# Two attention layers in one kernel: a ring of three key stacks, and a new order of start and side work in the fused second block

### What does this kernel compute?

```python
# layer 0
x = layer_norm(hidden, ln1_w, ln1_b)
q, k, v = x @ q_w + q_b, ctx @ k_w + k_b, ctx @ v_w + v_b         # 16 heads of 16
attn = softmax(where(mask, q @ k.T * scale, lowest))
hidden = (attn @ v) @ cproj_w + cproj_b + hidden
y = gelu(layer_norm(hidden, ln2_w, ln2_b) @ fc_w + fc_b) @ proj_w + proj_b
out0 = hidden + y
# layer 1
q, k, v = out0 @ Wq + bq, ctx @ Wk + bk, ctx @ Wv + bv            # 32 heads of 8, 8 key heads
attn = softmax(q @ k.T * scale + amask)
x = (attn @ v) @ Wo + bo + out0
result = (x - mean) * rsqrt(var + eps) * gamma + beta
```

### What does the change do?

- In the first block the stacks form a ring of three buffers in place of four. A load waits for the scoring of the unit three before.
- In the fused block one middle stage runs in front, in place of two; the second is spread over the slots of the first units, as the later ones are.
- The weights are loaded in three groups (middle, MLP, last) with a semaphore each, waited for where they are first used; constants of the stacks are issued behind the first two groups. The loads of SyncE are reordered, and some of the first stores and stack loads are issued by ScalarE.
- The positions of projections, transposes, middle and last stages in the 32 slots are new.
- GpSimd's order of residual, mask and key work is new.

```diff
-        stack_k = [sb(f"stack_k{i}", [128, HU, LKP], BF16) for i in range(4)]
-        stack_q = [sb(f"stack_q{i}", [128, HU, LQ], BF16) for i in range(4)]
+        stack_k = [sb(f"stack_k{i}", [128, HU, LKP], BF16) for i in range(3)]
+        stack_q = [sb(f"stack_q{i}", [128, HU, LQ], BF16) for i in range(3)]
...
-            return STACK * (UPI // 4 * i + w // 4 + 1)
+            return STACK * ((UPI * i + w) // 3 + 1)
+
+        def ring(i, w):
+            return (UPI * i + w) % 3
...
-                wait(sp, s_scored, SLOTS * (UPI * i + w - 3), apart=True)
+                wait(sp, s_scored, SLOTS * (UPI * i + w - 2), apart=True)
...
-    KV_AT = ({0: 0, 3: 1, 7: 2}, {1: 0, 3: 1, 5: 2})
-    T_AT = ({11: 0, 12: 1, 14: 2}, {6: 0, 7: 1, 10: 2})
-    MID = {"sums": 1, "o_t": 4, "cproj": 9, "y_t": 13, "fc0": 18, "fc1": 20, "proj": 25, "x_t": 28, "q": 30}
-    MID_FIRST = {"sums": 1, "o_t": 2, "cproj": 3, "y_t": 6, "fc0": 7, "fc1": 8, "proj": 12, "x_t": 13, "q": 14}
-    LAST = {"sums": 5, "o_t": 8, "oproj": 15}
+    KV_AT = {0: 0, 1: 1, 2: 2, 21: 0, 23: 1, 24: 2}
+    KV_FIRST = {1: (0, 0), 3: (0, 1), 5: (0, 2), 11: (1, 0), 15: (1, 1), 16: (1, 2)}
+    T_AT = {5: 0, 9: 1, 10: 2, 27: 0, 28: 1, 30: 2}
+    T_FIRST = {18: 0, 19: 1, 20: 2}
+    MID = {"sums": -13, "o_t": -10, "cproj": -7, "y_t": -3, "fc0": 6, "fc1": 8, "proj": 13, "x_t": 15, "q": 17}
+    MID_FIRST = {"sums": 0, "o_t": 2, "cproj": 4, "y_t": 6, "fc0": 7, "fc1": 8, "proj": 12, "x_t": 13, "q": 14}
+    LAST = {"sums": 3, "o_t": 7, "oproj": 11}
...
-            if p < 0:
-                return tuple(m for m in range(2) if MID_FIRST[stage] + 15 * m == at)
-            return (p + 2,) if MID[stage] == at and p + 2 < PAIRS else ()
+            ahead, when = (2, MID[stage] + 32) if MID[stage] < 0 else (1, MID[stage])
+            first = (0,) if p < 0 and MID_FIRST[stage] == at else ()
+            return first + ((p + ahead,) if when == at and 1 <= p + ahead < PAIRS else ())
...
             for dst, src in mid_weights:
                 act.dma_start(dst, src).then_inc(s_mid_w, 16)
+            for dst, src in mlp_weights:
+                act.dma_start(dst, src).then_inc(s_mlp_w, 16)
...
+            for dst, src in last_weights:
+                act.dma_start(dst, src).then_inc(s_last_w, 16)
             act.wait_ge(s_weights, 16 * len(weights))
             act.wait_ge(s_mid_w, 16 * len(mid_weights))
```

More of the change, by code:

```diff
@@ L151, in attention0 @@
         s_ctx = [sem(f"ctx_loaded{i}") for i in range(2)]
-        s_stack = [sem(f"stack_loaded{i}") for i in range(4)]
+        s_stack = [sem(f"stack_loaded{i}") for i in range(3)]
         s_ot = [sem(f"o_t_stored{i}") for i in range(2)]
@@ L188, in attention0 @@
                          (wq_sb[:], wq.rearrange("(k p) n -> p k n", p=128))]
-        MEMSETS = 14
+        MEMSETS = 12
         q_rows = q_stack.rearrange("u (d r) h t -> u r d h t", r=6)
@@ L212, in load_stack @@
             def load_stack(i, w):
-                s, u, n = w % 4, w % 2, PB * i + w // 2
+                s, u, n = ring(i, w), w % 2, PB * i + w // 2
                 if u == 0:
@@ L237, in _ @@
             sp.wait_ge(s_init, MEMSETS)
-            sp.wait_ge(s_ones, 64)
+            sp.wait_ge(s_ones, 48)
             def body(i):
@@ L259, in _ @@
         def _(pool):
-            for x in range(4):
+            for x in range(3):
                 nc.gpsimd.memset(stack_k[x][:, :, LK:LKP], 0.0).then_inc(s_init, 1)
@@ L272, in split_chunk @@
                     w = 2 * b + n // 3
-                    wait(pool, s_stack[(w - 2) % 4], stack_count(i, w - 2), apart=True)
+                    wait(pool, s_stack[ring(i, w - 2)], stack_count(i, w - 2), apart=True)
                 wait(pool, s_kd, c + 1, apart=True)
@@ L287, in body @@
                     wait(pool, s_ctx[b % 2], 32 * (PB // 2 * i + b // 2 + 2), apart=True)
-                    wait(pool, s_stack[(2 * b + 1) % 4], stack_count(i, 2 * b + 1), apart=True)
+                    wait(pool, s_stack[ring(i, 2 * b + 1)], stack_count(i, 2 * b + 1), apart=True)
                     nc.gpsimd.tensor_scalar(bias_row[b % 2][:], kmask_sb[b % 2][0:1, :], -1.0, BIG,
@@ L346, in body @@
                             act.wait_ge(s_mt, UPI * i + v + 2)
-                            nc.scalar.copy(stack_q[(v + 1) % 4][96:100].rearrange("p (a h) q -> p a h q", h=2),
+                            nc.scalar.copy(stack_q[ring(i, v + 1)][96:100].rearrange("p (a h) q -> p a h q", h=2),
                                            ex[0][96:100, :].rearrange("p (a h q) -> p a h q", a=4, h=2)[:, :, :, 0:LQ]
@@ L475, in max_scores @@
             def max_scores(i, w, pair):
-                s = w % 4
+                s = ring(i, w)
                 if pair == 0:
@@ L487, in exp_scores @@
             def exp_scores(i, v, slot):
-                s = v % 4
+                s = ring(i, v)
                 keys = slice(slot * KP, (slot + 1) * KP)
@@ L693, in fused1 @@
         s_weights, s_mid_w = sem("weights_loaded"), sem("middle_weights_loaded")
+        s_mlp_w, s_last_w = sem("mlp_weights_loaded"), sem("last_weights_loaded")
         s_init, s_base, s_rows, s_identb = sem("init_done"), sem("base_set"), sem("constant_rows_loaded"), sem("identb_done")
@@ L731, in middles, with projections, transposes @@
         def middles(p, stage, at):
-            if p < 0:
-                return tuple(m for m in range(2) if MID_FIRST[stage] + 15 * m == at)
-            return (p + 2,) if MID[stage] == at and p + 2 < PAIRS else ()
+            ahead, when = (2, MID[stage] + 32) if MID[stage] < 0 else (1, MID[stage])
+            first = (0,) if p < 0 and MID_FIRST[stage] == at else ()
+            return first + ((p + ahead,) if when == at and 1 <= p + ahead < PAIRS else ())
+        def projections(b, at):
+            if b < 0:
+                return (KV_FIRST[at],) if at in KV_FIRST else ()
+            return ((b + 2, KV_AT[at]),) if at in KV_AT and b + 2 < B else ()
+        def transposes(b, at):
+            if b < 0:
+                return ((0, T_FIRST[at]),) if at in T_FIRST else ()
+            return ((b + 1, T_AT[at]),) if at in T_AT and b + 1 < B else ()
         def lasts(p, stage, at):
@@ L745, in fused1 @@
                    (w_sb[:, :, 1, :], d["wv"].rearrange("(k p) n -> p k n", p=128)),
-                   (bkv[0:64, :], d["bk"][:]), (ident[:], d["ident"][:]), (i2[:], d["i2"][:])]
+                   (bkv[0:64, :], d["bk"][:]), (ident[:], d["ident"][:])]
         mid_weights = [(gather0[:], d["gather0"][:]), (bv0[:], d["bv0"][:]),
                        (wc[:], d["wc"].rearrange("(k p) n -> p k n", p=128)), (bc[:], row(d["bc"], D)),
-                       (lw[:], d["lw"][:]), (lb[:], d["lb"][:]), (bp[:], row(d["bp"], D)), (bf[:], d["bf"][:]),
+                       (lw[:], d["lw"][:]), (lb[:], d["lb"][:])]
@@ L750, in fused1 @@
+        mlp_weights = [(bp[:], row(d["bp"], D)), (bf[:], d["bf"][:]),
                        (wf[:], d["wf"].rearrange("(k p) n -> p k n", p=128)),
                        (wp[:], d["wp"].rearrange("(k p) n -> p k n", p=128)), (bq[:], d["bq"][:]),
-                       (wq[:], d["wq"].rearrange("(k p) n -> p k n", p=128)), (gather1[:], d["gather1"][:]),
-                       (bv1[:], d["bv1"][:]), (wo[:], d["wo"].rearrange("(k p) n -> p k n", p=128)),
-                       (bo[:], row(d["bo"], D)), (ga[:], row(d["gamma"], D)), (be[:], row(d["beta"], D))]
+                       (wq[:], d["wq"].rearrange("(k p) n -> p k n", p=128)), (i2[:], d["i2"][:])]
@@ L755, in fused1, with store_queries @@
+        last_weights = [(gather1[:], d["gather1"][:]), (bv1[:], d["bv1"][:]),
+                        (wo[:], d["wo"].rearrange("(k p) n -> p k n", p=128)), (bo[:], row(d["bo"], D)),
+                        (ga[:], row(d["gamma"], D)), (be[:], row(d["beta"], D))]
         MEMSETS, BASES = 11, 7
         q_rows = d["q_stack"]
+        def store_queries(eng, p, tiles):
+            x = p % 2
+            eng.wait_ge(s_qs, p + 1)
+            for m in tiles:
+                for r in range(6):
+                    eng.dma_start(q_rows[m, :, r, :, p * S:(p + 1) * S],
+                                  q_parts[x][:, Q_PART[r], m, :]).then_inc(s_qst[x], 16)
@@ L757, in fused1, with load_keys @@
+        def load_keys(eng, w, groups):
+            s, u, n = w % 4, w % UB, w // UB
+            eng.wait_ge(s_kp, 8 * (n + 1))
+            wait(eng, s_scored, SLOTS * (w - 3))
+            for g in groups:
+                first = PROD[g].start
+                for r in range(6):
+                    eng.dma_start(stack_k[s][first + r:first + 48:6, g, 0:LK],
+                                  k_parts[n % 2][16 * u + g:16 * u + 16:2, K_PART[r], :]).then_inc(s_stack[s], 16)
         block = ctx.enter_context(nc.Block())
@@ L771, in load_middle @@
                 sp.dma_start(x_in[x][0:S], d["x"][p * S:(p + 1) * S, :]).then_inc(s_in[x], 16)
[L773 to L779, removed]
             def store_out(p):
```

(66 more changed lines are left out.)

### What did one profiled run look like?

The page is one execution under the profiler, slowest core; times in us unless marked ns, Lnnn a source line. Parts: engine busy times, 40 slices in busy tenths (PEclk is TensorE's granted clock), DMA queues, the critical chain, the costliest instruction groups (busy, mean ns, idle before and its releaser), DMA issues.

```text
span 3274.3 us, 106480 instructions
## 1 busy us (share of the span) xinstructions
PE 3060.4 (93%) x43936; PEld 1924.9 (59%) x43936; DVE 2138.1 (65%) x5540; ACT 1541.3 (47%) x3537; POOL 1521.4 (46%) x1442
## 2 busy tenths in 40 slices
PE   5999999999999999946999999999999999999998
PEld 2566656666666666623566666666666666666655
DVE  3555555555555554424777887788778887888785
ACT  0333333333333333321655565555555555565555
POOL 3555555555554554406335463545254535453540
PEclk9999999999999999967999999999999999999999
DMA  7767767777777777642333333333333333333331
GB/s 152 168 150 169 170 159 160 167 162 164 168 170 157 171 170 164 128 121 55 99 90 105 97 103 96 105 93 103 94 106 93 106 92 106 96 106 97 94 77 34
DMA packets 325226, 402.31 MB, mean 123 GB/s; under 512 B 214940, under 2 KB 227996, under 8 KB 324744
## 3 DMA queue, kind: packets, MB, share of 16 engines
q1 hardware_dynamic: 302112, 387.36, 48.8%
q10 hardware_dynamic: 22632, 8.16, 1.4%
HBM read 149.98 MB, written 16.52 MB: 51 GB/s over the span
## 4 chain that ended last, share of the span: by engine, by line
PE 41%; DVE 12%; SPq 1%; issue 1%; ACTq 1%; DMA 0%; ACT 0%; POOL 0%; DVEq 0%
PE a_pv L1286 8%; DVE a_mx L1075 8%; PE a_ex L1261 8%; PE a_mx L1245 7%; PE a_ex L1264 7%; PE a_pj L1298 5%; PE a_pj L1328 3%; PE a_pj L1335 2%; PE a_pj L1316 1%; DVE a_pair_max L1075 1%; DVE a_act_t L1133 1%; PE a_ex L1273 1%; ACTq L945 1%; DVE a_square L1121 1%; PE a_pj L1308 1%
## 5 line engine op out<-in xcount | busy, mean ns | idle before, releaser
L1075 DVE CUSTOM_DVE_ANT_0 a_mx<-a_mx,a_mask_f 128x500 f32<-128x500 f32 x1536 | 1000.4, 708 | 326.3 <-PE a_mx L1245 324.5
L962 ACT ACTIVATE a_probs<-a_ex 128x448 f32<-128x448 f32 x1536 | 724.4, 545 | 488.1 <-PE a_ex L1264 486.6
L447 DVE TENSOR_REDUCE a_neg_max<-a_mx 128x1 f32<-128x1500 f32 x256 | 440.3, 1720 | 426.0 <-PE a_mx L482 426.0
L1264 PE MATMUL a_ex<-a_stack_q,a_stack_k 112*128 112x224 bf16 (+1 forms) x3072 | 551.6, 260 | 0.0
L1261 PE MATMUL a_ex<-a_i,a_stack_m 120*128 120x448 bf16 x1536 | 548.0, 357 | 0.0
L343 ACT ACTIVATE a_probs<-a_ex 128x448 f32<-128x448 f32 x768 | 362.9, 549 | 383.2 <-PE a_ex L494 383.2
L860 POOL TENSOR_SCALAR a_mask_f<-a_mask_f 128x1500 f32<-128x1500 f32 x32 | 127.8, 3994 | 697.4 <-DMA a_mask_f<-in_amask 676.6
L536 PE MATMUL a_pj<-a_w_sb,a_ctxt 128*128 128x256 f32 (+1 forms) x1536 | 391.7, 398 | 11.2 <-issue 7.2
L275 POOL CAST a_k_parts<-a_k 128x512 bf16<-128x512 f32 (+1 forms) x192 | 115.1, 599 | 597.8 <-DVE a_k L425 597.8
L1264 PEld LDWEIGHTS a_ex<-a_stack_q,a_stack_k 112*128 112x128 bf16 (+1 forms) x3072 | 302.0, 98 | 144.6 <-issue 1.3
L553 PE MATMUL a_pj<-a_ctxt,a_w_sb 128*128 128x512 f32 (+1 forms) x768 | 376.4, 613 | 9.9 <-DVE a_k L425 8.6
(11 more groups left out here) (133 smaller groups left out, 3838.2 us busy)
## 6 DMA issues: line engine op xcount, KB each, us to landing
a_stack_k<-a_k_parts SPq DMA_DIRECT2D x384, 375.0 KB
a_ctxt<-in_ctx_t SPq DMA_DIRECT2D x64, 1500.0 KB, 6.5
a_stack_k<-a_mask_p SPq DMA_DIRECT2D x256, 164.1 KB
a_stack_k<-a_k_parts SPq DMA_DIRECT2D x1536, 23.4 KB
a_mask_f<-in_amask SPq DMA_DIRECT2D x64, 328.1 KB
q_stack<-a_q_parts SPq DMA_DIRECT2D x378, 28.0 KB, 2.0
a_kmask<-in_kmask SPq DMA_DIRECT2D x32, 187.5 KB, 7.5
a_stack_q<-q_stack SPq DMA_DIRECT2D x64, 84.0 KB
```

What stands on the lines that cost most here:

```text
L447: nc.vector.tensor_reduce(neg_max[w % 2][:, pair:pair + 1], mx[:, :, 0:CH], AX.XY, ALU.max, negate=True).then_inc(s_mxd, 1)
L962: nc.scalar.activation(probs[t % NP][:], ex[slot % 3][:, 0:COLS], ACT.Exp).then_inc(s_exp, 1)
L1075: nc.vector.tensor_tensor_reduce(out=mx[j][:, 0:CH], in0=mx[j][:, 0:CH], in1=mask_f[x][:, c * CH:(c + 1) * CH], scale=1.0, scalar=-3.40282 ...
L1264: mm = nc.tensor.matmul(dst[:, g * 4 * LQ:(g + 1) * 4 * LQ], stack_k[s][0:ROWS_EXP[g], g, keys], stack_q[s][0:ROWS_EXP[g], 4 * g:4 * g + 4 ...
```

### What were the times without the change?

| | |
|---|---|
| time, median of 3 | 3265.12 us (3259.46 to 3274.89) |
| the profiled execution: time, span | 3276.05 us, 3274.3 us |
| PE busy | 3060.4 us (93%) |
| DVE busy | 2138.1 us (65%) |
| ACT busy | 1541.3 us (47%) |
| POOL busy | 1521.4 us (46%) |
| 120 to 800 us (first block): PE busy, DMA share, GB/s | 655.76 us, 0.73, 163 |
| 1430 to 1460 us (fused block starts): PE busy, granted clock | 5.51 us, 0.56 |
| 1460 to 1540 us: PE busy, granted clock | 50.19 us, 0.69 to 0.70 |
| 2000 to 2600 us (fused block, steady): PE, DVE busy | 586.18 us, 479.06 us |

### What did the forecast say?

It took the fused block's start as bound by latency and its steady part by TensorE, with VectorE in between. 3265 − 32 (front) − 22 (positions), with 0 for the ring, gave 3211 us, range 3160 to 3275.

### Did it help?

The edit cost 0.87% of the run time.

The changed kernel takes 3296.17 us (median of 6, 3282.29 to 3305.7) against 3264.2 us of the kernel before on the same chip. The ratio is 1.0087, with a 95% interval of 1.0069 to 1.0106: it is slower by 0.9%.

What follows compares the result with a forecast made beforehand.

Steps and rivals of the forecast that it cites:

- Shorter front of the fused block: Fused block's start, bound by latency: earlier weights and a second middle stage spread over running units, about 32 us less.
- 16 that come back in the units: Fused block's steady part: the spread second stage's TensorE pieces give back perhaps 16 us of the 41 saved in front.
- 13 for the earlier weights: Fused block's start: only six weight transfers stand ahead of the first middle stage, so its gate falls about 13 us.
- 41 for the second stage: Fused block's start: the second middle stage is spread over units already running, taking another 41 us off the front.
- 6 for a load: Fused block's start: the first stack still has to be loaded behind the queries, some 6 us.
- Ring of three in the first block: First block: the second stack load goes out nearly a unit (21.3 us) later and just fits its window, 0 us.
- New positions in the fused block: Slots without PV: nearly all get a TensorE event and the query split moves beside PV, 22 us less over 15 pairs.
- The forecast of 1.5 us for each pair: Fused block's steady part: the new positions save 1.5 us in each of 15 pairs, 22 us.
- The strongest way that the prediction gave for a slower kernel: First block: stack loads miss their window by 2 us in each of 64 units, 128 us; kernel 3339 us; slower 0.16.

### Why was the prediction wrong?

It forecast 3211 us, and the changed kernel took 3296.17. Its sum had three terms.

- **Shorter front of the fused block, 32 us less: right in kind, off in its parts.** The 32 are 48 less in front and 16 that come back in the units. From the last Exp of the first block to the first of the fused one the kernel took 139.3 us before and 102.6 after, 36.7 less. The stretch up to the first query projection became 22.6 us shorter, where the forecast had 13 for the earlier weights. The stretch from there to the first Exp became 14.0 us shorter, where the forecast had 41 for the second stage less 6 for a load. The two misses partly cancel, by luck. What came back in the units no run shows apart.
- **Ring of three in the first block, 0 us: nearly right.** The block's units took 1333.1 us in place of 1324.8, and its first Exp came 5.8 us earlier. With four buffers put back they took 1319.1 and the whole kernel 3287.16 us, with a range that overlaps the changed kernel's: a cost of a few us, not settled.
- **New positions in the fused block, 22 us less: this step failed.** The units of that block took 54.6 us more, where the new positions and the 16 us that come back from the front were to make 6 less. The step left VectorE's side work at the durations of the trace before, wherever it was moved, and looked only at what TensorE does in the slot. It named the move of the query split to a slot with PV as a gain, and didn't ask what GpSimd does in that slot.

The main cause is an overlap of VectorE and GpSimd. In slot 18 of the 32 slots of a pair of batches, where VectorE now splits the queries into bfloat16 parts (the query split), GpSimd splits the next batch's mask. The split's three operations with two inputs in SBUF took 0.39 us each before (384 to 393 ns) and 0.93, 1.37 and 1.34 us after, 2.5 us more together. The next slot's max tiles need VectorE before TensorE can go on, and that slot has no PV to fill the time: TensorE was busy for 1.32 us of 4, and in the 8 us behind that it was granted 0.77 and 0.80 of its clock. Slot 19 took 6.28 us and slot 20 4.79. With nothing moved but GpSimd's mask split, held back until the query split was done, the operations took 0.39 us, these slots 3.38 and 3.06 us, a pair of batches 107.1 us in place of 111.7, and the kernel 3218.89 us, 1.5% faster than the kernel before.

The Trainium skill, "SBUF — State Buffer", section "SBUF: two separate sides", says that VectorE, in an operation with two SBUF inputs, and a GpSimd operation that reads SBUF contend for one pair of ports, and that this is "an exclusive lock, not a bandwidth split". The trace agrees: of the 42 operations of the split in 14 pairs, 41 end 0.245 to 0.251 us after a GpSimd instruction beside them ends (the other one 0.294). VectorE's max tiles, which read one input from PSUM, took 705 ns on average where they lay wholly within a GpSimd instruction, and 709 where GpSimd did nothing.

How 2.5 us become 4.6 in a pair: with the overlap gone, and 2.92 us of VectorE work added at the same place, the kernel was back at 3296.19 us. A pair took 5.6 us more for 2.92 us of work, and the granted clock behind the stall was 0.51 and 0.64, where it was 1.00 without the added work. In the changed kernel a group of 48 PV matmuls behind the stall held the chain of waits for 2.36 us, twice the 1.18 us of the kernel before. So the wait costs itself, and then almost as much again at the lower clock.

That the load of a later batch's context rows, which lands in the same stretch, slows the operations is ruled out: in the run with the added work they took 0.39 us at a DMA share of 0.75. That the position itself is at fault is ruled out too, since the split is still at slot 18 in the kernel of 3218.89 us, whose mask split waits for it.

What remained of the new order, once the overlap was gone: the units of the fused block took 1690.6 us against 1705.0 before, though they now hold one more middle stage, and a pair 107.1 us against 108.3. The forecast of 1.5 us for each pair was near that 1.2. The strongest way that the prediction gave for a slower kernel, stack loads that miss their window at 2 us a unit, didn't happen: it would have been 128 us in a block that changed by 8.3.

VectorE's total shows none of this: it was busy for 2115.3 us after and for 2138.1 before. The durations of single operations did show the price ahead of the change: in the kernel before, two steps of the activation function took 1.37 and 1.20 us on average beside GpSimd's work (0.62 free of it, in the changed kernel). No run here shows what those overlaps cost the kernel before; its granted clock was 1.00 from 2000 to 2600 us all the same, against 0.97 in the changed kernel.

### What carries over to other kernels?

Before side work is moved, look at what every engine that shares something with it does in the new slot: for VectorE operations with two SBUF inputs that is GpSimd, and a duration from the old place doesn't hold in the new one. A slowed step is dear where TensorE waits for it and has nothing else to do, and total busy time doesn't show that. When an overlap can't be moved, one wait that orders the two engines can decide whether a rearrangement pays: here it was worth 77 us, and turned 0.9% slower into 1.5% faster.

### What did the runs show of the hardware?

- A VectorE operation on 128x224 with two SBUF inputs took 0.39 us alone and 0.93 to 1.37 us on average beside GpSimd's mask work, and ended about 0.25 us after a GpSimd instruction did.
- A stall that left TensorE busy for 1.3 to 1.6 of 4 us in one stretch was followed by a granted clock of 0.51 to 0.80 in the next two. VectorE work of 2.5 and 2.9 us that TensorE waited for cost 4.6 and 5.6 us in all. With 3.71 busy of 4 us in that place the clock stayed at 1.00.
